# Criss-cross attention: keys and queries split a second time, in column lines

## The chip, the cores and the metric

The kernel runs on one core of one Trainium2 chip. The time is the device time of one execution in microseconds; of the kernel before there are three runs, with a median of 5821.42 us (5795.24 to 5822.66), and one profiled execution. The engines are named TensorE (PE in the profile; PEld is its weight load), VectorE (DVE), ScalarE (ACT), GpSimd (POOL) and SyncE (SP, which here only issues DMAs). Each engine takes its instructions in order, waits for counting semaphores included.

## The reference

Eight images of 512 channels and 96 x 96 pixels pass two layers, all in float32.

```python
# layer 0: every pixel attends to its row and its column
q = einsum('nchw,oc->nohw', x, wq) + bq          # 64 channels
k = einsum('nchw,oc->nohw', x, wk) + bk          # 64 channels
v = einsum('nchw,oc->nohw', x, wv) + bv          # 512 channels
e_row = einsum('ncyx,ncyi->niyx', q, k)          # 96 energies along the row
e_col = einsum('ncyx,ncix->niyx', q, k)          # 96 along the column, own pixel masked
attn = softmax(concatenate([e_row, e_col], axis=1), axis=1)
out = einsum('niyx,ncyi->ncyx', a_row, v) + einsum('niyx,ncix->ncyx', a_col, v)
x = gamma * out + x
# layer 1: subtract the channel means, whiten groups of 16 channels over all images
xn = x - mean(x, axis=(0, 2, 3))
dec = inverse(cholesky((1 - EPS) * cov(group) + EPS * eye)) @ group
```

## The kernel before

Every image goes through four stages, in a loop over the eight images on each engine. First 24 pieces of x are projected to queries and keys, 128 rows by 9216 pixels (`qk_raw`, in half of the tensor `att`). Then comes the **tile loop** of 36 tiles of 256 pixels, the stage that the change touches. Then the values, written to and read back from DRAM, are multiplied with the attention and added to x (aggregation, 24 groups of lines for each of four channel blocks), with the products for the covariance beside it. After the last image the covariance is factored, and a last pass whitens everything.

Queries and keys are held as a high and a low half-precision part: `qk_part` on ScalarE scales a piece (a sixth of the plane, 1536 pixels) to `qk_hi`, `qk_rest` on VectorE subtracts that from the scaled original to give `qk_lo`, and two DMAs on ScalarE's queue move the key halves to the partitions of the queries (`move_high`, `move_low`). An energy line is three matmuls of these parts. Pieces 0 to 3 are made before tile 2, pieces 4 and 5 in tiles 2 and 3.

A tile t of the loop does on TensorE: two half projections of values (`project_v`, 12 matmuls each); in tiles 2 to 13 one group of energies ahead of each half (`energies`, 8 lines, 24 matmuls), twelve row groups first, twelve column groups behind them; in tiles 19 to 34 three `turn_attention` of four transposes, which bring the normalized attention to the layout that the aggregation wants. Line 144 gives a column line as a view of the row-major plane, with a step of 96 elements.

The other engines in a tile: ScalarE casts the two halves of the next tile of x (`high_part`), takes the high part of the values out of PSUM (`values_high`), issues the store of the tile before (`store_v`, behind a wait for `values_low` of that tile), and makes exponentials or the high part of turned attention. GpSimd makes the low part of x (`low_part`), masks the column groups (`mask`), and scales attention for the turns (`stage`). VectorE makes `values_low`, the line maxima, differences and sums, `qk_rest` and `turned_low`. The chain from one half tile to the next is: project_v on TensorE, high_part on ScalarE, low_part on GpSimd, project_v. The order on each engine is written out by hand in one loop over t per engine. The tile numbers (`E_FIRST`, `S_TILE`, `F_TILE`, `T_FIRST`, `R_LOAD`, `R_BIAS`, `TPT`) say which tile starts what.

Of the kernel before, what the change touches and what calls it, by code (L numbers as in the profile page):

```python
# [8 lines left out]
def criss_cross_whitening_kernel(nc, x, wq_t, bq, wk_t, bk, wv_t, bv, gamma, out):  # L9
# [4 lines left out]
    ALU = mybir.AluOpType  # L14
    ACT = mybir.ActivationFunctionType
# [3 lines left out]
    N, C, H, W = x.shape  # L19
    P = 128  # L20
    HW = H * W
    D = wq_t.shape[1]
# [35 lines left out]
    E_FIRST = 2  # L58
    E_LAST = E_FIRST + NG
    S_TILE = E_LAST + 2  # L60
    F_TILE = S_TILE + 2
    T_FIRST = F_TILE + 1
    TPT = 3
    X_AHEAD = 2
    R_LOAD = S_TILE + 1
    R_BIAS = R_LOAD + 3
# [6 lines left out]
    assert T_FIRST + NTR // TPT == NT - 1 and NTR % TPT == 0 and R_BIAS + 2 * YP < NT and NG // QP == SUB  # L73
    BIASED = KC * YP
    SMALL = 6
    CHAIN0 = 5
# [14 lines left out]
    with ctx:  # L91
# [49 lines left out]

        def qk_line(part, o, l):
            grid = part[0:D, :].rearrange("p (y x) -> p y x", x=W)
            return grid[:, l, :] if o == 0 else grid[:, :, l]

# [237 lines left out]
        def _(pool):  # L383
# [11 lines left out]
            with pool.Fori(0, N) as n:  # L395
# [22 lines left out]
                for t in range(NT):  # L418
                    g = (t - E_FIRST) * 2 - NG
                    i = (t - T_FIRST) * TPT  # L420
                    if 0 < g <= NG:
                        mask(g - 1)
                    if t + 1 < NT:
                        low_part(t + 1, 0)
                    if 0 <= i < NTR and i + 2 < NTR:
                        stage(i + 2)
                    if 0 <= g < NG:
                        mask(g)
# [5 lines left out]
                    for v in (3, 4):  # L434
                        if 0 <= i and i + v < NTR:
                            stage(i + v)

        @block.scalar
        def _(act):
# [13 lines left out]
            with act.Fori(0, N) as n:  # L453
# [46 lines left out]

                def qk_part(i):
                    nc.scalar.activation(qk_hi[:, i * PX:(i + 1) * PX], qk_raw[:, i * PX:(i + 1) * PX],
                                         ACT.Identity, scale=qk_up).then_inc(qk_high, 1)
# [4 lines left out]
                def move_high(i):  # L508
                    act.wait_ge(qk_high, n * QP + (i + 1))
                    move(i, qk_hi, k_hi)  # L510

                def move_low(i):
                    act.wait_ge(qk_low, n * QP + (i + 1))
                    move(i, qk_lo, k_lo)
# [27 lines left out]
                for t in range(E_FIRST, NT):  # L542
                    e = (t - E_FIRST) * 2
                    i = (t - T_FIRST) * TPT
                    if 0 < e <= LINES:
                        exponentials(e - 1)
# [8 lines left out]
                    if e < LINES:  # L555
                        exponentials(e)
                    if 0 <= i < NTR:
                        turned_high(i)
                    if t - E_FIRST < 3:
                        move_low(t - E_FIRST + 3)  # L560
                    if t + 1 < NT:
                        high_part(t + 1, 1)
                    values_high(t)
                    if t - E_FIRST < 2:
                        move_high(t - E_FIRST + 4)
                    if 0 <= i < NTR:
                        turned_high(i + 1)
                        turned_high(i + 2)
                    if 0 <= t - R_BIAS < 2 * YP:
                        add_bias(*divmod(t - R_BIAS, YP))  # L570
# [51 lines left out]
        def _(dve):  # L622
# [25 lines left out]
            with dve.Fori(0, N) as n:  # L648
# [31 lines left out]

                def qk_rest(i):
                    dve.wait_ge(qk_high, n * QP + (i + 1))
                    nc.vector.scalar_tensor_tensor(qk_lo[:, i * PX:(i + 1) * PX], qk_raw[:, i * PX:(i + 1) * PX], qk_up,
                                                   qk_hi[:, i * PX:(i + 1) * PX], ALU.mult, ALU.subtract).then_inc(qk_low, 1)

# [47 lines left out]
                for t in range(E_FIRST, NT):  # L733
                    e = (t - E_FIRST) * 2
                    i = (t - T_FIRST) * TPT
                    values_low(t - 1)
                    if e < LINES:
                        line_max(e)
                        line_minus(e)
                    if 0 < e <= LINES:  # L740
                        line_sum(e - 2)
                    if e < LINES:
                        line_max(e + 1)
                    if 0 < e <= LINES:
                        line_sum(e - 1)
                    if e < LINES:
                        line_minus(e + 1)
                    if t - E_FIRST < 2:
                        qk_rest(t - E_FIRST + 4)
                    if t == S_TILE:  # L750
                        dve.wait_ge(stat_t, n * 2 + 1)
# [13 lines left out]
                    for v in (-2, -1, 0):  # L765
                        if 0 <= i + v < NTR:
                            turned_low(i + v)
# [96 lines left out]
        def _(pe):  # L864
# [18 lines left out]
            with pe.Fori(0, N) as n:  # L883
# [10 lines left out]
                def energies(e):  # L894
                    o, g = divmod(e, NG)
                    if e < NG and e % SUB == 0:
                        pe.wait_ge(qk_low, n * QP + (e // SUB + 1))
                        pe.wait_ge(keys_moved[e // SUB], n * 32 + 32)
                    if e == 1:
# [3 lines left out]
                    for r in range(R):  # L903
                        l = g * R + r
                        parts = ((qk_lo, k_hi), (qk_hi, k_lo), (qk_hi, k_hi))
                        for i, (q, k) in enumerate(parts):
                            last = nc.tensor.matmul(e_lines[e % 2][0:H, r, :], qk_line(q, o, l), qk_line(k, o, l), start=i == 0, stop=i == 2)
                    last.then_inc(lines_ready, 1)
# [30 lines left out]
                for t in range(NT):  # L939
                    e = (t - E_FIRST) * 2  # L940
                    i = (t - T_FIRST) * TPT
                    for q in range(SUB):
                        if 0 <= e < LINES:
# [109 lines left out]
```

## Time and profile before

| | us |
|---|---|
| median of three runs | 5821.42 |
| profiled execution | 5818.8 |
| its span, first to last instruction | 5817.1 |
| TensorE busy, matmuls | 5124.9 (88%) |
| VectorE busy | 3031.8 (52%) |
| ScalarE busy | 2055.6 (35%) |
| GpSimd busy | 1267.8 (22%) |
| mean granted TensorE clock | 0.919 |

Busy shares are means over stages with different limits, so a stage has to be looked at by itself; the rows further down do that for one image. The granted clock is a share of full speed.

### The profile page before, as it was taken

The numbers are of one execution on the slowest core, as the hardware profiler recorded it, in microseconds if no ns is written. First come the engines' busy times: TensorE is split into PE (matmuls) and PEld (weight loads), VectorE is DVE, ScalarE is ACT, GpSimd is POOL, SyncE is SP. The second block draws the span as 40 slices with busy tenths as digits, with TensorE's granted clock in tenths as the row PEclk, the third lists the DMA queues.
The fourth block names the chain that finished last, engine by engine and source line by source line (L and its number), as shares of the span: only waits on it lengthen the run. The fifth ranks groups of instructions, "written<-read, shape, count | busy, mean of one in ns | idle before, by whom it ended". The sixth has DMA issues, their size and how long they took to land.

```text
span 5817.1 us, 112173 instructions
## 1 busy us (share of the span) xinstructions
PE 5124.9 (88%) x41538; PEld 4072.8 (70%) x41538; DVE 3031.8 (52%) x3879; ACT 2055.6 (35%) x2847; POOL 1267.8 (22%) x1067
## 2 busy tenths in 40 slices
PE   8997999789988999799978998899978998777777
PEld 6877687777777687778777777768777777733333
DVE  6445654566355744565356644574456545543333
ACT  3242335233433335223523343333523352322222
POOL 1440036002520135003600253013500361000000
PEclk9898989889998989899988999898989998889999
DMA  6379836994589737983699558973799369979999
GB/s 218 120 213 278 260 106 210 263 282 154 181 217 270 230 110 211 280 274 104 210 245 276 178 167 211 283 234 104 217 275 284 102 204 240 284 291 428 428 428 405
DMA packets 854754, 1377.88 MB, mean 237 GB/s; under 512 B 41008, under 2 KB 729680, under 8 KB 822480
## 3 DMA queue, kind: packets, MB, share of 16 engines
q1 hardware_dynamic: 647536, 898.83, 54.2%
q10 hardware_dynamic: 206688, 471.95, 21.6%
q8 instruction: 337, 5.52, 0.4%
q14 instruction: 193, 1.58, 0.1%
HBM read 898.21 MB, written 453.55 MB: 232 GB/s over the span
## 4 chain that ended last, share of the span: by engine, by line
issue 66%; POOL 15%; DMA 11%; PE 6%; DVE 1%; SPq 1%; POOLq 0%; ACT 0%; ACTq 0%; DVEq 0%
DMA att<-y_dram 9%; POOL xs L398 8%; POOL pbuf L412 5%; POOL att L404 3%; PE bank L1014 2%; PE pair L1014 1%; DMA vbuf<-v_dram 1%; PE pair L966 1%; PE pair L891 1%; DMA xs<-v_dram 1%; PE misc L986 0%; SPq L330 0%; ACT vbuf L465 0%; PE bank L976 0%; SPq L311 0%
## 5 line engine op out<-in xcount | busy, mean ns | idle before, releaser
L891 PE MATMUL pair<-wv_hi,xs 128*128 128x512 f32 x4608 | 1648.5, 423 | 19.1 <-POOL xs L398 11.5
L398 POOL TENSOR_TENSOR xs<-xt,xs 128x512 fp32r<-128x512 f32 x576 | 790.8, 1374 | 3530.6 <-ACT xs L458 3529.9
L783 DVE SCALAR_TENSOR_TENSOR qk<-pair,cst,qk 128x768 f32<-128x768 f32 x768 | 781.3, 1017 | 761.7 <-PE pair L966 760.0
L891 PEld LDWEIGHTS pair<-wv_hi,xs 128*128 128x128 f32 x4608 | 922.5, 200 | 247.1 <-issue 27.3
L891 PE MATMUL pair<-wv_lo,xs 128*128 128x512 f32 x2304 | 949.0, 412 | 0.0
L653 DVE SCALAR_TENSOR_TENSOR vbuf<-pair,cst,vbuf 128x512 f16<-128x512 f32 x576 | 405.6, 746 | 788.8 <-ACT vbuf L465 788.8
L458 ACT CAST xs<-xt 128x512 fp32r<-128x512 f32 x576 | 379.3, 660 | 1207.0 <-PE pair L891 1168.3
L583 ACT ACTIVATE ytr<-bank,cst 128x512 f16<-128x512 f32 x384 | 262.9, 687 | 1039.6 <-PE bank L976 528.6
L922 PE MATMUL bank<-att,wqk 128*128 128x384 f32 x1536 | 516.4, 499 | 43.2 <-issue 43.2
L966 PE MATMUL pair<-att,vbuf 96*128 96x96 f16 x6144 | 359.3, 225 | 207.5 <-DMA vbuf<-v_dram 204.8
L891 PEld LDWEIGHTS pair<-wv_lo,xs 128*128 128x128 f32 x2304 | 463.8, 201 | 84.7
L966 PEld LDWEIGHTS pair<-att,vbuf 96*128 96x128 f16 x6144 | 326.9, 109 | 226.7 <-issue 202.7
L852 DVE TENSOR_SCALAR att<-pair,cst 128x384 f32<-128x384 f32 x384 | 237.2, 618 | 458.7 <-DMA out<-att 307.8
L922 PEld LDWEIGHTS bank<-att,wqk 128*128 128x128 f32 x1536 | 297.7, 195 | 251.4 <-issue 60.5
L966 PE MATMUL pair<-att,xs 96*128 96x96 f16 x6144 | 351.3, 221 | 122.8 <-DMA xs<-v_dram 110.0
L1014 PE MATMUL bank<-att,vbuf 128*128 128x384 f32 x720 | 312.9, 516 | 151.2 <-DMA att<-y_dram 150.4
L966 PEld LDWEIGHTS pair<-att,xs 96*128 96x128 f16 x6144 | 317.0, 107 | 149.4 <-issue 114.8
L700 DVE TENSOR_REDUCE xmax<-att 128x1536 f32 x192 | 332.2, 1750 | 154.5 <-DMA att<-x 115.4
L966 PE MATMUL pair<-att,xt 96*128 96x96 f16 x6144 | 357.1, 224 | 37.3 <-DMA xt<-v_dram 21.5
L607 ACT ACTIVATE att<-bank,cst 128x384 f32<-128x384 f32 x384 | 210.7, 579 | 486.9 <-DMA out<-att 385.8
L966 PEld LDWEIGHTS pair<-att,xt 96*128 96x128 f16 x6144 | 326.6, 109 | 53.3 <-issue 31.5
L488 ACT ACTIVATE qk<-qk,cst 128x1536 f32<-128x1536 f32 x192 | 297.5, 1574 | 181.2 <-DMA qk<-x 181.2
(138 smaller groups left out, 6705.8 us busy)
## 6 DMA issues: line engine op xcount, KB each, us to landing
att<-x SPq DMA_DIRECT2D x192, 768.0 KB, 5.7
xt<-x SPq DMA_DIRECT2D x288, 512.0 KB, 3.7
v_dram<-vbuf ACTq DMA_DIRECT2D x288, 512.0 KB, 4.9
qk<-x SPq DMA_DIRECT2D x192, 768.0 KB, 10.5
y_dram<-qk ACTq DMA_DIRECT2D x192, 768.0 KB, 8.4
out<-att ACTq DMA_DIRECT2D x128, 1152.0 KB, 19.1
att<-y_dram SPq DMA_DIRECT2D x120, 1152.0 KB, 17.8
xt<-v_dram SPq DMA_DIRECT2D x256, 384.0 KB, 9.2
```

The lines of the kernel that those rows point to most:

```text
L398: pool.tensor_tensor(xs[:, q, 1, :, :], xt[:, t % 2, :, q::SUB], xs[:, q, 0, :, :].bitcast(F32), ALU.subtract).then_inc(xs_lo, 1)
L412: pool.tensor_tensor(pstage[:, i % 2, :, :], att_lines[:, l:l + RT, :], factor[:, l:l + RT].unsqueeze(2).broadcast_to([H, RT, H]), ALU.mul ...
L458: nc.scalar.copy(xs[:, q, 0, :, :], xt[:, t % 2, :, q::SUB]).then_inc(xs_hi, 1)
L488: nc.scalar.activation(piece, piece, ACT.Identity, bias=out_bias[:, cc:cc + 1]).then_inc(biased, 1)
L583: nc.scalar.activation(ytr_slots[u][:, :, 0:P], turn_ps[u].rearrange("p (s c) -> p s c", c=P), ACT.Copy, scale=y_up).then_inc(bank_high, 1)
L653: last = nc.vector.scalar_tensor_tensor(vout[:, u, :, q, 1, :], pair[:, u, q, :].rearrange("p (k c) -> p k c", c=P), v_up, vout[:, u, :, q ...
L700: nc.vector.tensor_reduce(xmax[:, ds(j * QS + u, 1)], xq[:, u, :, :], AX.XY, ALU.max, apply_absolute_value=True).then_inc(x_seen, 1)
L783: nc.vector.scalar_tensor_tensor(dst, part, v_down, dst, ALU.mult, ALU.add).then_inc(pair_free, 1)
L891: last = nc.tensor.matmul(pair[:, t % 2, q, :], lhs, rhs, start=i == 0, stop=i == len(terms) - 1)
L922: last = nc.tensor.matmul(bank[:, u % 2, 0:TQ], wqk[:, k, :], xq[:, u, k, :], start=k == 0, stop=k == KC - 1)
L966: last = nc.tensor.matmul(agg_lines[a % 2][:, r, :], vin[v][0:H, r, vh * P:(vh + 1) * P], att_parts[:, a * R + r, ah, :], start=i == 0, st ...
L1014: nc.tensor.matmul(dst, wmat[:, cc, :], src[:, (2 * b + e) * FB:(2 * b + e + 1) * FB], start=True, stop=True).then_inc(fin_ready[e], 1)
```

## The change

The column energies no longer read a strided view. Once the row groups have read a piece, the same raw plane is scaled and split a second time, into the same tensors, but in column order: piece i then holds the columns 16i to 16i + 15, each as 96 neighbouring elements. The strided read moves from TensorE's operands to the one read by ScalarE (`qk_part(c, 1)`) and VectorE (`qk_rest(c, 1)`), and the keys are moved by DMA a second time. The column pieces are made in tiles 6 to 11, one a tile; the column groups follow in tiles 12 to 17 instead of 8 to 13. The later stages shift: statistics from tile 16 to 20, and the 48 turns from sixteen tiles of three to twelve tiles of four (tiles 23 to 34), two behind each half projection.

```diff
-    E_LAST = E_FIRST + NG
-    S_TILE = E_LAST + 2
+    C_SPLIT = E_FIRST + QP - 2
+    C_FIRST = C_SPLIT + QP
+    S_TILE = C_FIRST + QP + 2
     F_TILE = S_TILE + 2
     T_FIRST = F_TILE + 1
-    TPT = 3
+    TPT = 4
     X_AHEAD = 2
-    R_LOAD = S_TILE + 1
+    R_LOAD = S_TILE
...
+    def first_group(t):
+        if E_FIRST <= t < E_FIRST + QP:
+            return (t - E_FIRST) * 2
+        if C_FIRST <= t < C_FIRST + QP:
+            return NG + (t - C_FIRST) * 2
+        return None
...
-        def qk_line(part, o, l):
-            grid = part[0:D, :].rearrange("p (y x) -> p y x", x=W)
-            return grid[:, l, :] if o == 0 else grid[:, :, l]
+        raw_cols = qk_raw.rearrange("p (y x) -> p x y", x=W)
+
+        def qk_piece(part, i):
+            return part[:, i * PX:(i + 1) * PX].rearrange("p (l j) -> p l j", j=H)
+
+        def raw_piece(o, i):
+            lines = PX // H
+            return qk_piece(qk_raw, i) if o == 0 else raw_cols[:, i * lines:(i + 1) * lines, :]
+
+        def qk_line(part, l):
+            return part[0:D, l * H:(l + 1) * H]
...
+                def qk_part(i, o=0):
+                    if o == 1:
+                        act.wait_ge(lines_ready, n * LINES + (2 * i + 2))
+                    nc.scalar.activation(qk_piece(qk_hi, i), raw_piece(o, i), ACT.Identity, scale=qk_up).then_inc(qk_high, 1)
...
                     if 0 <= i < NTR:
                         turned_high(i)
+                        turned_high(i + 1)
                     if t - E_FIRST < 3:
                         move_low(t - E_FIRST + 3)
+                    if 0 <= c < QP:
+                        qk_part(c, 1)
+                    if 0 < c <= QP:
+                        move_low(c - 1, 1)
                     if t + 1 < NT:
                         high_part(t + 1, 1)
                     values_high(t)
...
+                    if 0 <= c < QP:
+                        move_high(c, 1)
                     if 0 <= i < NTR:
-                        turned_high(i + 1)
                         turned_high(i + 2)
+                        turned_high(i + 3)
...
+                def qk_rest(i, o=0):
+                    dve.wait_ge(qk_high, n * (2 * QP) + (o * QP + i + 1))
+                    nc.vector.scalar_tensor_tensor(qk_piece(qk_lo, i), raw_piece(o, i), qk_up,
+                                                   qk_piece(qk_hi, i), ALU.mult, ALU.subtract).then_inc(qk_low, 1)
...
+                    if 0 <= t - C_SPLIT < QP:
+                        qk_rest(t - C_SPLIT, 1)
...
                 def energies(e):
                     o, g = divmod(e, NG)
-                    if e < NG and e % SUB == 0:
-                        pe.wait_ge(qk_low, n * QP + (e // SUB + 1))
-                        pe.wait_ge(keys_moved[e // SUB], n * 32 + 32)
+                    if e % SUB == 0:
+                        pe.wait_ge(qk_low, n * (2 * QP) + (e // SUB + 1))
+                        pe.wait_ge(keys_moved[g // SUB], n * 64 + (o * 32 + 32))
...
                         project_v(t, q)
                         if 0 <= i < NTR:
-                            turn_attention(i + q)
-                    if 0 <= i < NTR:
-                        turn_attention(i + 2)
+                            turn_attention(i + 2 * q)
+                            turn_attention(i + 2 * q + 1)
```

On ScalarE a tile without energies or turns reads like this before (the whole of tile 17; L471 is the store, L458 the casts of the next tile, L465 the high part of the values; the wait for `pair_free` is the one for VectorE's `values_low`):

```order
L470 REGISTER_ALU
L471 ISA [waits pair_free]
L471 DMA v_dram<-vbuf 128x4x512
L455 REGISTER_ALU
L457 REGISTER_ALU [waits x_loaded0]
L458 CAST xs<-xt 128x512 [waits unit_read]
L457 REGISTER_ALU [waits x_loaded0]
L458 CAST xs<-xt 128x512 [waits unit_read]
L465 ACTIVATE vbuf<-pair,cst 128x2x4x128 [waits v_stored1,unit_read]
```

The same engine now, in tile 9, where a column piece is made (L489 is the store, L476 the casts, L522 the scaled copy of the column piece, L525 the moves of keys, L483 the high part of the values):

```order
L489 ISA [waits pair_free]
L489 DMA v_dram<-vbuf 128x4x512
L473 REGISTER_ALU
L475 REGISTER_ALU [waits x_loaded0]
L476 CAST xs<-xt 128x512 [waits unit_read]
L522 ACTIVATE qk<-att,cst 128x1536 [waits lines_ready]
L525 DMA qk<-qk 64x1536 [waits qk_low]
L475 REGISTER_ALU [waits x_loaded0]
L476 CAST xs<-xt 128x512 [waits unit_read]
L483 ACTIVATE vbuf<-pair,cst 128x2x4x128 [waits v_stored1,unit_read]
L528 REGISTER_ALU
L525 DMA qk<-qk 64x1536 [waits qk_high]
```

The copy and the move of the low part of the piece before stand between the two casts, and the move of the high part behind the values.

VectorE in tile 8 before, where the first column groups are (L653 is `values_low`, L662 the maxima, L668 the differences, L678 the sums of the row groups of tile 7):

```order
L653 SCALAR_TENSOR_TENSOR vbuf<-pair,cst,vbuf 128x4x128 [waits v_high]
L653 SCALAR_TENSOR_TENSOR vbuf<-pair,cst,vbuf 128x4x128
L661 REGISTER_ALU
L662 TENSOR_REDUCE stat<-bank 96x8 [waits lines_ready]
L668 TENSOR_TENSOR att<-bank,stat 96x768 [waits group_max]
L678 TENSOR_REDUCE stat<-att 96x8 [waits exp_done]
L661 REGISTER_ALU
L662 TENSOR_REDUCE stat<-misc 96x8 [waits lines_ready]
L678 TENSOR_REDUCE stat<-att 96x8 [waits exp_done]
L668 TENSOR_TENSOR att<-misc,stat 96x768 [waits group_max]
```

And now, in tile 8 and on into tile 9 (L680 is `values_low`, L705 the sums, L710 the subtraction of a column piece):

```order
L680 SCALAR_TENSOR_TENSOR vbuf<-pair,cst,vbuf 128x4x128 [waits v_high]
L680 SCALAR_TENSOR_TENSOR vbuf<-pair,cst,vbuf 128x4x128
L705 TENSOR_REDUCE stat<-att 96x8 [waits exp_done] x2
L709 REGISTER_ALU
L710 SCALAR_TENSOR_TENSOR qk<-att,cst,qk 128x1536 [waits qk_high]
L678 REGISTER_ALU
L680 SCALAR_TENSOR_TENSOR vbuf<-pair,cst,vbuf 128x4x128 [waits v_high]
```

The maxima and differences have left this tile, and each subtraction stands ahead of the next tile's `values_low`.

## Rows read from the trace of the kernel before

**Rows 1.** The page's 40 slices: granted TensorE clock, in tenths

```profile
PEclk9898989889998989899988999898989998889999
```

**Rows 2.** Windows of all engines: one image at tile borders, the last image's column tiles

```profile
core 0: us, PE busy (x) PEld busy (x) DVE busy (x) ACT busy (x) POOL busy (x), PEclk, DMA share, GB/s
716.78:729.53 12.75, 12.48 (x73) 10.01 (x73) 7.72 (x6) 9.77 (x10) 5.45 (x4) 1.00 0.45 118
729.53:771.10 41.57, 41.57 (x361) 33.26 (x361) 36.86 (x41) 22.81 (x27) 16.34 (x11) 1.00 0.56 173
771.10:880.93 109.83, 109.83 (x482) 91.53 (x481) 47.79 (x56) 27.21 (x34) 37.85 (x25) 0.80 0.21 68
880.93:910.59 29.66, 28.39 (x124) 22.37 (x123) 11.66 (x22) 12.99 (x18) 14.94 (x11) 1.00 0.79 239
910.59:1021.95 111.36, 107.69 (x577) 85.83 (x577) 45.27 (x78) 71.65 (x107) 79.76 (x80) 1.00 0.67 215
...
4575.59:4681.92 106.33, 106.33 (x483) 89.29 (x481) 47.80 (x56) 27.28 (x34) 37.82 (x25) 0.84 0.22 70
```

**Rows 3.** Windows of line 907 alone: one row group, two column groups (PE, PEld, clock)

```profile
736.67:737.87 1.20, 1.20 (x24) 1.15 (x24) 1.00 0.84 313
797.32:801.47 4.15, 4.15 (x24) 3.99 (x24) 0.91 0.13 29
805.92:810.08 4.16, 4.16 (x24) 4.00 (x24) 1.00 0.00 0
```

**Rows 4.** Timeline of VectorE, ScalarE, GpSimd, tiles 2 and 3 (start, duration, instruction, idle before)

```profile
731.01 1.40 DVE L653 SCALAR_TENSOR_TENSOR vbuf<-pair,cst,vbuf 128x512 f16<-128x512 f32 x2
...
732.58 0.38 ACTq L471 DMA_DIRECT2D v_dram<-vbuf  x1
733.01 1.58 ACT L502 ACTIVATE qk<-att,cst 128x1536 f16<-128x1536 f32 x1 [2.50 <-DVE vbuf L653]
734.30 0.47 ACTq L506 DMA_DIRECT2D qk<-qk  x1
734.50 0.63 ACT L458 CAST xs<-xt 128x512 fp32r<-128x512 f32 x1
...
736.03 2.10 DVE L683 SCALAR_TENSOR_TENSOR qk<-att,cst,qk 128x1536 f16<-128x1536 f32 x1
738.49 1.41 DVE L653 SCALAR_TENSOR_TENSOR vbuf<-pair,cst,vbuf 128x512 f16<-128x512 f32 x2 [0.35 <-ACT vbuf L465]
...
745.11 1.80 DVE L683 SCALAR_TENSOR_TENSOR qk<-att,cst,qk 128x1536 f16<-128x1536 f32 x1
...
745.82 2.27 POOL L398 TENSOR_TENSOR xs<-xt,xs 128x512 fp32r<-128x512 f32 x1 [1.82 <-ACT xs L458]
```

**Rows 5.** Lines 814 and 815: VectorE adds contiguous, and with one source transposed

```profile
L814 DVE TENSOR_TENSOR xt<-xt x1: 414/414/414, 5090.2 to 5090.2; 32x256 f32<-32x256 f32 x1
...
L815 DVE TENSOR_TENSOR xt<-xt x1: 577/577/577, 5090.7 to 5090.7; 32x256 f32<-32x256 f32 x1
```

**Rows 6.** Timeline of VectorE and TensorE around the turns of tile 23

```profile
940.97 1.01 DVE L688 SCALAR_TENSOR_TENSOR att<-bank,att 96x384 f16<-96x384 f32 x2
...
941.57 0.54 PE L914 MATMUL bank<-ident,pbuf 96*96 96x96 f32 x4 [0.23 <-DVE att L688]
...
944.71 0.82 PE L914 MATMUL bank<-ident,pbuf 96*96 96x96 f32 x8
945.32 0.48 PE L891 MATMUL pair<-wv_hi,xs 128*128 128x512 f32 x1
```

**Rows 7.** GpSimd's low part, mask and stage: min/median/max ns, first and last start

```profile
L398 POOL TENSOR_TENSOR xs<-xt,xs x576: 1290/1312/2830, 70.4 to 4823.0; 128x512 fp32r<-128x512 f32 x192
...
L404 POOL TENSOR_TENSOR att<-att,off_diag x96: 1814/1826/1861, 158.3 to 4684.7; 96x768 f32<-96x768 f32 x96
...
L412 POOL TENSOR_TENSOR pbuf<-att,stat x384: 817/827/842, 279.5 to 4821.1; 96x384 f32<-96x384 f32 x192
```

**Rows 8.** Window of all engines in the last pass

```profile
5180.00:5190.00 10.00, 7.17 (x21) 3.65 (x21) 2.68 (x6) 2.36 (x5) 0.00 (x0) 1.00 1.01 426
```

More of the change, by code:

```diff
@@ L418, in _ @@
                 for t in range(NT):
-                    g = (t - E_FIRST) * 2 - NG
+                    e, late = first_group(t), first_group(t - 1)
                     i = (t - T_FIRST) * TPT
-                    if 0 < g <= NG:
-                        mask(g - 1)
+                    if late is not None and late >= NG:
+                        mask(late + 1 - NG)
                     if t + 1 < NT:
                         low_part(t + 1, 0)
[L425 to L428, printed above, removed]
+                    for v in (2, 3):
+                        if 0 <= i and i + v < NTR:
+                            stage(i + v)
+                    if e is not None and e >= NG:
+                        mask(e - NG)
                     if t + 1 < NT:
@@ L433, in _ @@
                         stage(1)
-                    for v in (3, 4):
+                    for v in (4, 5):
                         if 0 <= i and i + v < NTR:
@@ L499, in _, with move_high, move_low @@
                             high_part(0, q)
-                def qk_part(i):
-                    nc.scalar.activation(qk_hi[:, i * PX:(i + 1) * PX], qk_raw[:, i * PX:(i + 1) * PX],
-                                         ACT.Identity, scale=qk_up).then_inc(qk_high, 1)
+                def qk_part(i, o=0):
+                    if o == 1:
+                        act.wait_ge(lines_ready, n * LINES + (2 * i + 2))
+                    nc.scalar.activation(qk_piece(qk_hi, i), raw_piece(o, i), ACT.Identity, scale=qk_up).then_inc(qk_high, 1)
                 def move(i, part, moved):
                     act.dma_start(moved[0:D, i * PX:(i + 1) * PX], part[D:2 * D, i * PX:(i + 1) * PX]).then_inc(keys_moved[i], 16)
-                def move_high(i):
-                    act.wait_ge(qk_high, n * QP + (i + 1))
+                def move_high(i, o=0):
+                    act.wait_ge(qk_high, n * (2 * QP) + (o * QP + i + 1))
                     move(i, qk_hi, k_hi)
-                def move_low(i):
-                    act.wait_ge(qk_low, n * QP + (i + 1))
+                def move_low(i, o=0):
+                    act.wait_ge(qk_low, n * (2 * QP) + (o * QP + i + 1))
                     move(i, qk_lo, k_lo)
@@ L542, in _ @@
                 for t in range(E_FIRST, NT):
-                    e = (t - E_FIRST) * 2
+                    e, late = first_group(t), first_group(t - 1)
                     i = (t - T_FIRST) * TPT
-                    if 0 < e <= LINES:
-                        exponentials(e - 1)
+                    c = t - C_SPLIT
+                    if late is not None:
+                        exponentials(late + 1)
                     store_v(t - 1)
@@ L554, in _ @@
                         high_part(t + 1, 0)
-                    if e < LINES:
+                    if e is not None:
                         exponentials(e)
@@ L679, in line_sum @@
                                             AX.X, ALU.add).then_inc(sums_done, 1)
[L681 to L684, printed above, removed]
+                def qk_rest(i, o=0):
+                    dve.wait_ge(qk_high, n * (2 * QP) + (o * QP + i + 1))
+                    nc.vector.scalar_tensor_tensor(qk_piece(qk_lo, i), raw_piece(o, i), qk_up,
+                                                   qk_piece(qk_hi, i), ALU.mult, ALU.subtract).then_inc(qk_low, 1)
                 def turned_low(i):
@@ L733, in _ @@
                 for t in range(E_FIRST, NT):
-                    e = (t - E_FIRST) * 2
+                    e, late = first_group(t), first_group(t - 1)
                     i = (t - T_FIRST) * TPT
                     values_low(t - 1)
-                    if e < LINES:
+                    if e is not None:
                         line_max(e)
                         line_minus(e)
-                    if 0 < e <= LINES:
-                        line_sum(e - 2)
-                    if e < LINES:
+                    if late is not None:
+                        line_sum(late)
+                    if e is not None:
                         line_max(e + 1)
-                    if 0 < e <= LINES:
-                        line_sum(e - 1)
-                    if e < LINES:
+                    if late is not None:
+                        line_sum(late + 1)
+                    if e is not None:
                         line_minus(e + 1)
@@ L764, in _ @@
                         nc.vector.tensor_copy(fac_c, fac_ps).then_inc(factors, 1)
-                    for v in (-2, -1, 0):
+                    for v in (-2, -1, 0, 1):
                         if 0 <= i + v < NTR:
@@ L906, in energies @@
                         for i, (q, k) in enumerate(parts):
-                            last = nc.tensor.matmul(e_lines[e % 2][0:H, r, :], qk_line(q, o, l), qk_line(k, o, l), start=i == 0, stop=i == 2)
+                            last = nc.tensor.matmul(e_lines[e % 2][0:H, r, :], qk_line(q, l), qk_line(k, l), start=i == 0, stop=i == 2)
                     last.then_inc(lines_ready, 1)
@@ L939, in _ @@
                 for t in range(NT):
-                    e = (t - E_FIRST) * 2
+                    e = first_group(t)
                     i = (t - T_FIRST) * TPT
                     for q in range(SUB):
-                        if 0 <= e < LINES:
+                        if e is not None:
                             energies(e + q)
```

## The prediction

> **What bounds the kernel now.** I read the slices of the page first, then a table of windows, then the chain of single instructions at the places found. The slices show a granted TensorE clock of 0.8 to 0.9 for most of the span [rows 1], so something in every image draws it down. The windows cut one image at its tile borders [rows 2]; in every window of the tile loop but one the clock is 1.00. The exception is 771.10:880.93, tiles 7 to 13, which hold the twelve column groups: 109.83 us at a clock of 0.80, with TensorE busy for all of it, VectorE for 47.79, ScalarE for 27.21, GpSimd for 37.85 and the DMA share at 0.21. TensorE alone bounds this stage. The five tiles before it carry two row groups each and take 41.57 us, 8.31 a tile. A tile without groups takes 5.7 us: the window of tiles 0 and 1 is 12.75, which holds two tiles and one group of 1.3 us ((8.31 - 5.7)/2).
>
> Why a column group is dear stands in three windows [rows 3]: 24 matmuls of a row group take 1.20 us, 24 of a column group 4.15 and 4.16, and the third of these ran at a granted clock of 1.00, as the first did. So the clock is not the cause. Same count, shape and output banks; what differs is that line 144 hands TensorE a column of the row-major plane, one element out of every 96, as weights and as moving operand. The low clock comes on top: of 109.83 us, 12 x 4.16 and 1.2 are groups, the other 58.7 are 14 half projections of 4.19 us, where at full clock one takes 2.85.
>
> The working is set against the profiled execution: 5818.8 us (span 5817.1 and 1.7 around it), 2.6 us under the median of the runs.
>
> **What goes.** In the changed kernel every group reads a contiguous line. Tiles 7 to 13 of before then cost 7 x 5.7 + 13 x 1.3 = 56.8 us (13, for the last row group lies in tile 7). Before they cost 109.83 in this image and 106.33 in the last [rows 2]; the mean is 108.1. Saved: 51.3 us an image. That the column tiles reach 8.3 us needs GpSimd's masks to fit: two low parts of 1.31 and two masks of 1.83 are 6.3 us of the 8.3 [rows 7], and in the row tiles GpSimd is busy for only 16.34 of 41.57. VectorE has the work it already does in the row tiles (36.86 of 41.57 busy, two second parts among it). I cost the masks at nothing; if that cover fails, 0.5 us in six tiles is 3 us an image.
>
> **What is moved.** 48 transposes go from sixteen tiles of three to twelve tiles of four. A tile of three takes 111.36/16 = 6.96 us [rows 2]. A fourth turn adds 0.31 (two turns from 944.71 to the projection at 945.32) [rows 6]. The first turn of a tile now waits 0.23 us for VectorE's second part, and VectorE makes two of these back to back in 1.01; a second turn right behind the first waits for the second of them, some 0.2 us more. So 12 x 7.48 + 4 x 5.7 = 112.6, against 111.36: a loss of 1.2 us an image. GpSimd has 2 x 1.31 + 4 x 0.83 = 5.9 us of the 7.5 in such a tile [rows 7]; should it fall behind (0.4 us a tile), it costs 5 us an image; without the second wait the loss is a gain of 1.2.
>
> **What is added.** Six scaled copies on ScalarE, six subtractions on VectorE, and twelve moves of keys on ScalarE's queue, in tiles 6 to 11. They are not hidden, since in-order queues tie them into a ring. ScalarE stops at store_v(t-1) until VectorE has ended values_low(t-1); then it issues the store, casts the next tile's first half, and copies the piece; VectorE's subtraction waits for the copy, and values_low(t) stands behind the subtraction. Behind the stopped store stand the next casts, which GpSimd and TensorE wait for. The first split shows each link [rows 4]: values_low ends at 732.41, ScalarE is free at 733.01 (0.60), the copy takes 1.58, the cast 0.63 (0.6 with overlap), the subtraction 1.80, values_low 1.40. With 0.05 for the hand-over the ring is 6.03 us with contiguous reads, little over a tile's 5.7.
>
> But the new copies read the plane by columns. No row of before shows ScalarE doing that. Lower bound: nothing, 1.58 and 1.80 as they are. Nearest row: VectorE adding 256 elements takes 414 ns with contiguous sources, 577 with one source transposed [rows 5], 0.64 ns an element; over 1536 elements 0.98 us. Upper bound: what TensorE pays, (4.16 - 1.20) us over 24 x 96 elements, 1.28 ns an element or 1.97 us. I take VectorE's own 0.98 for both engines. Also, a subtraction and a GpSimd low part that meet hold each other up: the one at 736.03 took 2.10 instead of 1.80, the low part at 745.82 took 2.27 and ended 1.2 us behind the subtraction [rows 4]. With 0.3 for that the ring is 6.03 + 1.96 + 0.3 = 8.3 us, 2.6 over a plain tile, and TensorE stands still for those 2.6. Walked through: tiles 6 and 7 still hide their pieces (ScalarE is busy for 22.81 of 41.57 us in row tiles, and TensorE has a finished tile's output to write beside the one being read); from piece 1 to piece 5 the ring closes four times, 4 x 2.6 = 10.4; tile 12 waits about 0.5 for the last one. I charge 11 us an image. The bounds: contiguous prices 4 x 0.3, so 1.5; TensorE's prices give a ring of 10.3, 4 x 4.6 + 0.5, so 19. The moves need no room of their own: 0.47 us of issue each, which runs on while ScalarE's engine works [rows 4], and a piece is wanted five tiles later.
>
> The Trainium skill has a rule against this change here: "Vector Engine (DVE) Microarchitecture Reference", section 5.2, says that VectorE streams at full rate only while neighbouring elements come in adjacent pairs, and gives 1.73 to 2.51 ns a column for single elements with a hop, by the size of the step, against 1.05. The trace's 0.64 ns extra is the low end of that; its high end would make a subtraction 3.8 us, by estimate, and the time 5540.
>
> **Sum.** 51.3 - 1.2 - 11 = 39.1 us an image, times 8 is 313; 5818.8 - 313 = 5506. Loads, aggregation, products and the last pass keep their order; the residual pieces and their biases move three tiles later together, so the distance from load to use stays.
>
> **Rivals.**
> *Cheap copies.* If the strided reads cost nothing, the ring nearly fits under TensorE: 51.3 - 1.2 - 1.5 = 48.6, times 8, gives 5430. For it: ScalarE and VectorE idle much in plain tiles (11.66 and 12.99 busy of 29.66). Against it: rows 5, and a column read tripled TensorE's price.
> *Dear ring.* Copies at TensorE's price: 51.3 - 1.2 - 19 = 31.1, and 5570. The same figure is reached by way of the clock: if TensorE's halts in tiles 8 to 12 bring it to the 0.80 of the column stretch, ten half projections take 1.34 more each, up to 13 us an image, part of it under the ring. Against the clock: in the last pass TensorE is busy for 7.17 of 10 us at a granted 1.00 [rows 8], and here it would be busy for 5.7 of 8.3. The skill's "TensorE: Matmul & The Clock Gate", section "HAM oscillation", tells of waits that bring the clock down again and again; the last pass does not show it at that share.
> *Slower than before.* The one mechanism is the ring: its four closings would have to eat 50 us, 12.5 each, a ring of 18.2 us. Copy and subtraction would take 6 us more each, 4 ns an element, three times TensorE's price. At 5 ns an element the ring is 21.7, 64 us are lost, and the time is 5818.8 + 8 x 14 = 5930. Nothing in rows 3 to 5 is near that.
> *The groups stay slow.* If contiguous operands did not bring 4.16 to 1.3, the costs alone would stand: 5818.8 + 8 x 12 = 5915. Against it is the pair of windows at clock 1.00.
>
> **Numbers.** Likeliest 5506, with 5460 to 5545 its own range: chance 0.58. Cheap copies (5400 to 5460) 0.16, dear ring (5545 to 5650) 0.22, slower by the ring 0.02, groups slow 0.02. The range that should hold 8 in 10 is 5425 to 5615: below, the cheap case; above, the dear ring with the masks' 3 and the turns' 4 us an image more (5626). About 0.5% (29 us) can be told from no change here; the cases under 5790 hold 0.95 or more, those within 29 us of before about 0.01, slower 0.04.
>
> **What will show it.** Right: column groups of about 1.2 us at clock 1.00; column tiles of 8.3; VectorE's column subtraction near 2.8 us, ScalarE's copy near 2.55; tiles 8 to 11 of about 8.3 with TensorE idle before a projection, released by GpSimd's low part; turn tiles near 7.5. Wrong: copies of 1.6 (cheap) or over 3.5 us (dear); a clock under 1.00 in tiles 8 to 12; column tiles over 8.6, with GpSimd's mask as the releaser.

## The result, and the profile after

The changed kernel takes 5522.84 us, the median of four runs (5504.69 to 5531.93); the kernel before takes 5822.04 (5795.24 to 5831.62, four runs). The ratio is 0.949 with an interval of 0.9456 to 0.9524. The forecast of 5506 lies 17 us below, inside its range. The profiled execution of after is the quickest of its four (5504.69, span 5503.0), so stages are compared with each other and whole times by medians.

The slices of the page (granted TensorE clock in tenths) still dip, as in [rows 1], in fewer slices: ten at 8 and one at 7, where before 16 were at 8:

```profile
PEclk9998999899988999799989998899989998899999
```

The windows of one image, cut at tile borders as in [rows 2], and the whole tile loop of this and of the last image. A border is the first projection of a tile, so the first energy group of a tile counts with the tile before. The stages are tiles 0 and 1; 2 to 6; 7 to 12, where the column pieces (made in tiles 6 to 11) are felt; 13 to 17 with the column groups; 18 to 22; and 23 to 34 with the turns:

```profile
core 0: us, PE busy (x) PEld busy (x) DVE busy (x) ACT busy (x) POOL busy (x), PEclk, DMA share, GB/s
679.59:692.37 12.78, 12.52 (x72) 10.00 (x72) 7.73 (x6) 9.77 (x10) 5.46 (x4) 1.00 0.45 117
692.37:733.90 41.53, 41.53 (x360) 33.27 (x361) 37.32 (x42) 25.21 (x28) 16.00 (x10) 1.00 0.57 174
733.90:786.79 52.89, 43.25 (x243) 33.22 (x241) 36.15 (x30) 32.67 (x29) 29.49 (x13) 0.94 0.53 155
786.79:827.02 40.23, 40.23 (x338) 32.29 (x337) 33.06 (x40) 19.38 (x24) 31.86 (x21) 1.00 0.44 144
827.02:856.80 29.78, 28.46 (x125) 22.47 (x124) 11.96 (x23) 12.84 (x17) 14.94 (x11) 1.00 0.86 268
856.80:946.34 89.54, 87.08 (x482) 68.24 (x481) 39.31 (x70) 61.14 (x94) 69.20 (x72) 1.00 0.67 211
679.59:952.08 272.49, 258.80 (x1635) 203.89 (x1635) 167.85 (x212) 164.49 (x202) 168.27 (x130) 0.99 0.60 184
4244.32:4516.15 271.83, 258.11 (x1635) 203.81 (x1635) 167.78 (x212) 164.48 (x202) 168.79 (x130) 0.99 0.60 185
```

The column stage runs at a granted 1.00 with TensorE busy throughout: 40.23 is four tiles of 8.3 and tile 17 with one group, 7.0. The only window with a lower clock and an idle TensorE is 7 to 12. Without stops it would take 39.4 (four groups of 1.3, one in tile 7, one in 11 and two in 12, and six times 5.7); it takes 52.89, so the second split costs 13.5 us an image. The loop took 305.17 + 5.7 for the last tile = 310.9 in this image before [rows 2]; in the last image it took this:

```profile
4521.31:4828.39 307.08, 302.44 (x1638) 245.36 (x1639) 151.65 (x206) 146.34 (x196) 155.66 (x130) 0.94 0.50 156
```

Now it takes 272.49 and 271.83. All eight loops of the two traces together give 294 us, 36.7 an image, against 299 between the medians.

TensorE's timeline shows the first column group of 24 matmuls, before 4.15 [rows 3] and now 1.27, and every stop of this window, each at the head of a half projection. In brackets stand the idle time and what ended it:

```profile
747.77 0.50 PE L920 MATMUL pair<-wv_hi,xs 128*128 128x512 f32 x1 [3.98 <-POOL xs L415]
...
756.46 0.50 PE L920 MATMUL pair<-wv_hi,xs 128*128 128x512 f32 x1 [1.31 <-POOL xs L415]
...
765.17 0.50 PE L920 MATMUL pair<-wv_hi,xs 128*128 128x512 f32 x1 [2.66 <-POOL xs L415]
...
773.88 0.50 PE L920 MATMUL pair<-wv_hi,xs 128*128 128x512 f32 x1 [1.34 <-POOL xs L415]
776.86 1.27 PE L936 MATMUL bank<-qk 64*96 64x96 f16 x24
...
782.64 0.50 PE L920 MATMUL pair<-wv_hi,xs 128*128 128x512 f32 x1 [0.35 <-POOL xs L415]
```

The first four restarts are 8.69, 8.71 and 8.71 us apart. What sets that period is in the timeline of the other three engines, the same places as [rows 4] (L489 store, L476 cast, L522 copy, L710 subtraction, L680 `values_low`, L415 low part, L495 an exponential):

```profile
737.98 0.38 ACTq L489 DMA_DIRECT2D v_dram<-vbuf  x1
738.54 0.65 ACT L476 CAST xs<-xt 128x512 fp32r<-128x512 f32 x1 [2.73 <-DVE vbuf L680]
739.71 0.94 ACT L495 ACTIVATE att<-att,cst 96x768 f32<-96x768 f32 x1 [0.52 <-DVE att L695]
740.56 3.17 ACT L522 ACTIVATE qk<-att,cst 128x1536 f16<-128x1536 f32 x1
...
744.35 3.37 POOL L415 TENSOR_TENSOR xs<-xt,xs 128x512 fp32r<-128x512 f32 x1 [3.77 <-ACT xs L476]
...
748.10 0.37 ACTq L489 DMA_DIRECT2D v_dram<-vbuf  x1
748.58 0.67 ACT L476 CAST xs<-xt 128x512 fp32r<-128x512 f32 x1 [2.47 <-DVE vbuf L680]
749.15 3.04 ACT L522 ACTIVATE qk<-att,cst 128x1536 f16<-128x1536 f32 x1
749.33 1.31 POOL L415 TENSOR_TENSOR xs<-xt,xs 128x512 fp32r<-128x512 f32 x1 [1.61 <-ACT xs L476]
752.22 3.08 DVE L710 SCALAR_TENSOR_TENSOR qk<-att,cst,qk 128x1536 f16<-128x1536 f32 x1 [2.58 <-ACT qk L522]
753.16 3.25 POOL L415 TENSOR_TENSOR xs<-xt,xs 128x512 fp32r<-128x512 f32 x1 [2.51 <-ACT xs L476]
755.21 1.41 DVE L680 SCALAR_TENSOR_TENSOR vbuf<-pair,cst,vbuf 128x512 f16<-128x512 f32 x2
756.78 0.38 ACTq L489 DMA_DIRECT2D v_dram<-vbuf  x1
757.34 0.66 ACT L476 CAST xs<-xt 128x512 fp32r<-128x512 f32 x1 [3.24 <-DVE vbuf L680]
```

From the store at 748.10 the work goes through cast, copy, subtraction and `values_low` to the store at 756.78 with no gap over 0.6: 8.68 us. GpSimd's low part of 1.31 takes 3.25 where it meets the subtraction; it ends at 756.41 and TensorE starts at 756.46. In tile 7, before the ring is in step, the distance is 10.12 (737.98 to 748.10): there an exponential, which waited for VectorE, stands between cast and copy.

The granted clock fell twice in this window, behind the two longest stops. These are the half projections after the stops of 3.98 and 2.66:

```profile
747.77:752.22 4.45, 4.45 (x12) 3.50 (x13) 1.88 (x3) 3.61 (x2) 1.31 (x1) 0.62 0.70 201
765.17:769.62 4.45, 4.45 (x13) 3.50 (x13) 0.15 (x1) 3.61 (x2) 1.31 (x1) 0.62 0.68 199
```

Each took 4.45 us, where one at a granted 1.00 takes 2.86 (from 738.05, the second of tile 7).

The lines by duration (min, median, max in ns) give the copies: six row pieces and six column pieces of one image on ScalarE, then the column pieces on VectorE.

```profile
L522 ACT ACTIVATE qk<-att,cst x6: 1566/1576/1577, 679.9 to 703.3; 128x1536 f16<-128x1536 f32 x6
...
L522 ACT ACTIVATE qk<-att,cst x6: 3038/3075/3175, 730.3 to 775.3; 128x1536 f16<-128x1536 f32 x6
...
L710 DVE SCALAR_TENSOR_TENSOR qk<-att,cst,qk x6: 2848/3064/3094, 733.4 to 778.4; 128x1536 f16<-128x1536 f32 x6
```

### The profile page after: what moved, and what is told of

Read it like the earlier page. It is cut to its first block, busy times and chain, and to the rows that moved or that the text cites. A ratio compares the mean times of both kernels' runs of the same rounds, so it can differ in the third digit from the quotient of the medians.

```text
span 5503.0 us, 112469 instructions
## 1 busy us (share of the span) xinstructions
PE 4764.1 (87%) x41538; PEld 3757.9 (68%) x41538; DVE 3160.7 (57%) x3927; ACT 2212.7 (40%) x2895; POOL 1369.1 (25%) x1067
## 4 chain that ended last, share of the span: by engine, by line
issue 61%; POOL 20%; DMA 12%; PE 6%; DVE 1%; SPq 1%; POOLq 0%; ACT 0%; ACTq 0%; DVEq 0%
POOL xs L415 11%; DMA att<-y_dram 9%; POOL pbuf L429 5%; POOL att L421 3%; PE bank L1042 2%; PE pair L1042 1%; DMA xs<-v_dram 1%; PE pair L994 1%; PE pair L920 1%; DMA vbuf<-v_dram 0%; PE misc L1014 0%; POOLq L414 0%; PE bank L1004 0%; SPq L347 0%; PE bank L943 0%
## 5 line engine op out<-in xcount | busy, mean ns | idle before, releaser
L415 POOL TENSOR_TENSOR xs<-xt,xs 128x512 fp32r<-128x512 f32 x576 | 891.4, 1549 | 3118.9 <-ACT xs L476 3118.0
L920 PE MATMUL pair<-wv_hi,xs 128*128 128x512 f32 x4608 | 1569.0, 406 | 98.1 <-POOL xs L415 90.4
L920 PEld LDWEIGHTS pair<-wv_hi,xs 128*128 128x128 f32 x4608 | 877.8, 190 | 320.5 <-POOL xs L415 121.7
L920 PE MATMUL pair<-wv_lo,xs 128*128 128x512 f32 x2304 | 911.3, 396 | 0.0
L680 DVE SCALAR_TENSOR_TENSOR vbuf<-pair,cst,vbuf 128x512 f16<-128x512 f32 x576 | 405.3, 745 | 576.9 <-ACT vbuf L483 576.9
L476 ACT CAST xs<-xt 128x512 fp32r<-128x512 f32 x576 | 377.4, 657 | 765.0 <-PE pair L920 579.4
L920 PEld LDWEIGHTS pair<-wv_lo,xs 128*128 128x128 f32 x2304 | 440.8, 191 | 78.3
L994 PE MATMUL pair<-att,xs 96*128 96x96 f16 x6144 | 368.9, 227 | 119.8 <-DMA xs<-v_dram 111.9
L994 PEld LDWEIGHTS pair<-att,xs 96*128 96x128 f16 x6144 | 335.6, 110 | 145.3 <-issue 112.6
L634 ACT ACTIVATE att<-bank,cst 128x384 f32<-128x384 f32 x384 | 223.1, 581 | 476.0 <-DMA out<-att 320.0
```

The source lines that it names most:

```text
L415: pool.tensor_tensor(xs[:, q, 1, :, :], xt[:, t % 2, :, q::SUB], xs[:, q, 0, :, :].bitcast(F32), ALU.subtract).then_inc(xs_lo, 1)
L476: nc.scalar.copy(xs[:, q, 0, :, :], xt[:, t % 2, :, q::SUB]).then_inc(xs_hi, 1)
L680: last = nc.vector.scalar_tensor_tensor(vout[:, u, :, q, 1, :], pair[:, u, q, :].rearrange("p (k c) -> p k c", c=P), v_up, vout[:, u, :, q ...
L920: last = nc.tensor.matmul(pair[:, t % 2, q, :], lhs, rhs, start=i == 0, stop=i == len(terms) - 1)
L994: last = nc.tensor.matmul(agg_lines[a % 2][:, r, :], vin[v][0:H, r, vh * P:(vh + 1) * P], att_parts[:, a * R + r, ah, :], start=i == 0, st ...
```

## The experiments

The theory: the gain is the stride taken from TensorE, and what is given back is the ring of copy, subtraction, `values_low` and store. Its rivals: the masks or the clock limit the column tiles; the stops come from the clock or from GpSimd's contention rather than from the ring. The kernels ran in two sets, beside the kernel before, whose medians there were 5816.93 and 5813.48 us. "Tiles 7 to 12" is the window of all engines from the first projection of tile 7 to that of tile 13, 52.89 in the changed kernel. All ratios are to the kernel before.

**Column energies without the stride, in the kernel before.**

```diff
-            return grid[:, l, :] if o == 0 else grid[:, :, l]
+            return grid[:, l, :]
```

> The kernel before, with one edit: a column group reads the row line of the same number, so all its operands are contiguous (the column energies are then those of rows). Nothing is added or moved. If the stride of TensorE's operands alone makes the column stage dear, tiles 7 to 13 take 56.8 us instead of 108.1, with a clock of 1.00, and the time is 5822 - 8 x 51.3 = 5412 us. If something else in the column stage limits it (the masks, the longer wait for the sums, the clock by itself), groups or tiles stay long and the time stays over 5700.

Measured 5408.47, ratio 0.9298 (0.9282 to 0.9313). Tiles 7 to 13, the window that took 109.83 [rows 2]:

```profile
719.44:776.29 56.85, 56.85 (x483) 45.61 (x481) 46.38 (x56) 27.60 (x34) 37.89 (x25) 1.00 0.40 131
```

TensorE is busy for all of it at a granted 1.00, and GpSimd's masks hide beneath it. The stride was the cause both of the long groups and of the low clock of that stretch: only the operands' step was changed.

**The second split with contiguous reads, in the changed kernel.**

```diff
-            return qk_piece(qk_raw, i) if o == 0 else raw_cols[:, i * lines:(i + 1) * lines, :]
+            return qk_piece(qk_raw, i)
```

> The changed kernel, with the second copy and the second subtraction reading the plane in row order (the column pieces then hold rows). All instructions, waits and moves stay. Theory of the ring of store, cast, copy, subtraction and low part: with copies of 1.58 and subtractions of 1.82 instead of 3.10 and 3.05 the ring shrinks from 8.7 to about 6.1 us, and the 13.4 us that tiles 7 to 12 take over their plain price shrink to 1.5 to 3 an image: 5430 to 5440 us. If the added instructions and moves as such cost the 13.4 us, whatever they read, it stays over 5490.

Measured 5427.0, ratio 0.9342 (0.932 to 0.9363). The window of tiles 7 to 12, and two stores on ScalarE's queue:

```profile
721.11:761.94 40.83, 40.13 (x242) 30.77 (x241) 28.53 (x30) 24.87 (x28) 23.04 (x14) 1.00 0.71 213
```
```profile
743.77 0.38 ACTq L489 DMA_DIRECT2D v_dram<-vbuf  x1
...
749.84 0.38 ACTq L489 DMA_DIRECT2D v_dram<-vbuf  x1
```

With the same instructions at the same places the ring is 6.07 (the prediction put the contiguous ring at 6.03), and 1.4 of the 13.5 us remains (1.5 in the prediction's cheap case). The strided reads cost 12.1 us an image; that the work is there at all costs little.

**Two halves of that.** ScalarE alone contiguous, then VectorE alone:

```diff
-                    nc.scalar.activation(qk_piece(qk_hi, i), raw_piece(o, i), ACT.Identity, scale=qk_up).then_inc(qk_high, 1)
+                    nc.scalar.activation(qk_piece(qk_hi, i), raw_piece(0, i), ACT.Identity, scale=qk_up).then_inc(qk_high, 1)
```

> The changed kernel, with ScalarE's second copy alone reading the plane in row order (the high parts then hold rows); VectorE's subtraction still reads columns. The ring loses 1.53 us of its 8.7, so four periods lose 6 us an image and the time is about 5475. If VectorE's subtraction and GpSimd's wait for it set the period, and not the sum around the ring, less than 2 us an image go and the time stays over 5505.

```diff
-                    nc.vector.scalar_tensor_tensor(qk_piece(qk_lo, i), raw_piece(o, i), qk_up,
+                    nc.vector.scalar_tensor_tensor(qk_piece(qk_lo, i), raw_piece(0, i), qk_up,
```

> The changed kernel, with VectorE's second subtraction alone reading the plane in row order (the low parts are then wrong); ScalarE's copy still reads columns. If the period is a sum around the ring, it loses the 1.1 to 1.2 us that the stride adds to the subtraction, 4.6 us an image, and the time is about 5486; with the 55 us that ScalarE's part alone gave this makes the 96 us that both gave. If the two are not in one chain, the shares do not add up: near 5523 or near 5470.

Measured 5467.67, ratio 0.9398 (0.9383 to 0.9414), and 5466.87, ratio 0.9401 (0.9382 to 0.942). The windows of tiles 7 to 12, of the first kernel and of the second:

```profile
728.67:775.38 46.71, 40.23 (x242) 30.79 (x240) 35.54 (x30) 24.77 (x28) 30.92 (x14) 1.00 0.62 185
```
```profile
727.23:773.99 46.76, 40.19 (x242) 30.78 (x240) 29.00 (x30) 32.60 (x29) 24.19 (x14) 1.00 0.62 183
```

Each half gives 6.2 or 6.1 of the 12.1, and they add up, as links of one ring do. Both did better than expected. ScalarE's is its price: four closings at 1.5 us. VectorE's subtraction is 1.24 shorter (3.06 to 1.82), 5.0 over four closings. The other 1.1 us lies in the first stop, as the subtraction and TensorE's restarts of the second kernel show:

```profile
L710 DVE SCALAR_TENSOR_TENSOR qk<-att,cst,qk x6: 1817/1819/1821, 726.8 to 766.0; 128x1536 f16<-128x1536 f32 x6
...
738.87 0.50 PE L920 MATMUL pair<-wv_hi,xs 128*128 128x512 f32 x1 [1.74 <-POOL xs L415]
746.40 0.50 PE L920 MATMUL pair<-wv_hi,xs 128*128 128x512 f32 x1 [1.59 <-POOL xs L415]
```

The period is 7.53, down by 1.2; the stop in tile 8 is 1.74 instead of 3.98, down by 2.2, since two subtractions stand ahead of it: behind that of tile 6 the first cast of tile 7 comes 1.2 sooner in its tile, and the low part beneath that of tile 7 is 1.0 shorter (2.38 for 3.37). The stop of 0.35 in tile 12 is gone.

The clock is no cause of its own here. In the first of the two kernels tile 8 took 8.4 us at a granted 1.00 in four images and 9.7 to 10.0 at 0.83 to 0.85 in the other four, behind equal stops of 2.64 to 2.67; yet the windows of tiles 7 to 12 differ by less than 0.5. Against the 46.71 at 1.00 above stands one of the others:

```profile
1316.63:1363.71 47.08, 41.50 (x242) 32.00 (x240) 35.55 (x30) 24.65 (x28) 29.49 (x14) 0.96 0.62 184
```

**The ring opened.** The store of the tile before moves behind the second cast in tiles 6 to 11:

```diff
-                    store_v(t - 1)
+                    if not 0 <= c < QP:
+                        store_v(t - 1)
...
                         high_part(t + 1, 1)
+                    if 0 <= c < QP:
+                        store_v(t - 1)
                     values_high(t)
```

> The changed kernel, with ScalarE's store_v(t-1) of tiles 6 to 11 moved behind the second cast, so that the copy no longer waits for the values_low that stands behind the subtraction before it. No duration changes. If the ring is what costs, the four periods fall from 8.7 to some 6.3 us (copy, casts, values and issue on ScalarE), and the time to about 5450. If the sum of work does (GpSimd held by the subtraction, ScalarE's 3.1 us copy), the periods stay over 8 and the time over 5498.

Measured 5475.28, ratio 0.9419 (0.9397 to 0.944): a gain on the changed kernel, but a miss by 25 us. The window of tiles 7 to 12:

```profile
732.19:779.34 47.15, 40.62 (x242) 32.33 (x241) 36.30 (x30) 32.84 (x29) 25.89 (x13) 0.96 0.64 186
```

and the two stops of TensorE that are left:

```profile
746.10 0.50 PE L923 MATMUL pair<-wv_hi,xs 128*128 128x512 f32 x1 [4.02 <-POOL xs L415]
...
761.37 0.50 PE L923 MATMUL pair<-wv_hi,xs 128*128 128x512 f32 x1 [2.50 <-POOL xs L415]
```

Tile 9 takes 5.4 us now, so the even period of 8.7 is gone: the wait for the store was a link. That is worth 5.7 of the 13.5 us; 7.8 stay. Tile 8's stop stays as long as it was, 4.02 against 3.98, so that one does not need the ring. ScalarE and GpSimd in tile 7 of this kernel show what it is:

```profile
738.03 0.94 ACT L495 ACTIVATE att<-att,cst 96x768 f32<-96x768 f32 x1 [2.12 <-DVE att L698]
...
738.88 3.16 ACT L522 ACTIVATE qk<-att,cst 128x1536 f16<-128x1536 f32 x1
...
742.66 4.66 POOL L415 TENSOR_TENSOR xs<-xt,xs 128x512 fp32r<-128x512 f32 x2 [5.36 <-ACT xs L476]
```

ScalarE waits 2.12 us for VectorE's difference of the last row groups, which stands behind the first piece's subtraction, and the copy stands behind that. Copy, second cast and subtraction come late, and two low parts are held beneath the subtraction. Two more edits follow from it.

**The copy first.** On top of the edit before, the copy moves ahead of the exponentials:

```diff
                         high_part(t + 1, 0)
+                    if 0 <= c < QP:
+                        qk_part(c, 1)
                     if e is not None:
...
-                    if 0 <= c < QP:
-                        qk_part(c, 1)
```

> The kernel with the store behind the copy (5475 us), and in tiles 6 and 7 the copy also ahead of the exponentials of the same tile, which wait for VectorE. The copy of tile 7 then ends some 4 us sooner, and the low part of tile 8 starts before the subtraction instead of being held by it. If that hold makes the one stop of 4.0 us in tile 8, the stop goes and the time is about 5445. If VectorE's lag behind the row tiles makes it, the stop stays or moves a tile on, and the time stays over 5465.

Measured 5454.59, ratio 0.9388 (0.9372 to 0.9403); the interval overlaps a little with that of the edit before, so the 20 us between them are likely rather than firm. The stop in tile 8 shrank, to 2.72 in the image read, and did not go; the time lies between the two that were expected, so the late copy is a part of that stop and not all of it.

**The subtraction in two halves**, so that GpSimd can get in between them; alone, and on top of the last edit:

```diff
-                    nc.vector.scalar_tensor_tensor(qk_piece(qk_lo, i), raw_piece(o, i), qk_up,
-                                                   qk_piece(qk_hi, i), ALU.mult, ALU.subtract).then_inc(qk_low, 1)
+                    half = PX // H // (1 + o)
+                    for h in range(1 + o):
+                        part = slice(h * half, (h + 1) * half)
+                        last = nc.vector.scalar_tensor_tensor(qk_piece(qk_lo, i)[:, part, :], raw_piece(o, i)[:, part, :], qk_up,
+                                                              qk_piece(qk_hi, i)[:, part, :], ALU.mult, ALU.subtract)
+                    last.then_inc(qk_low, 1)
```

> The changed kernel, with each column subtraction cut into two instructions of eight lines. If GpSimd's low part is held for as long as one instruction of VectorE runs, it gets in between the halves: its longest duration falls from 3.4 to about 2.8 us and TensorE's stops behind it shrink by up to 1.4 us. But the ring then carries the low part between the halves, up to 1.3 us more a period: by the ring 5523 to 5565, not faster. If GpSimd's wait sets the period and not the ring, the time falls by 4 x 1.4 us an image to about 5480.

Alone it measured 5558.3, ratio 0.9562 (0.9546 to 0.9578): slower than the changed kernel. Its window of tiles 7 to 12, and VectorE, GpSimd and the stores in a tile of the ring:

```profile
738.66:796.49 57.83, 45.43 (x243) 34.25 (x241) 41.69 (x36) 31.33 (x28) 20.71 (x13) 0.91 0.50 148
```
```profile
754.94 0.37 ACTq L489 DMA_DIRECT2D v_dram<-vbuf  x1
...
759.07 4.07 DVE L713 SCALAR_TENSOR_TENSOR qk<-att,cst,qk 128x768 f16<-128x768 f32 x2 [2.58 <-ACT qk L522]
759.67 2.14 POOL L415 TENSOR_TENSOR xs<-xt,xs 128x512 fp32r<-128x512 f32 x1 [2.19 <-ACT xs L476]
...
764.62 0.38 ACTq L489 DMA_DIRECT2D v_dram<-vbuf  x1
```

GpSimd's low part falls from 3.25 to 2.14 us, and VectorE's two halves stretch from 3.08 to 4.07. The low part is what TensorE waits for, and the subtraction is a link of the ring; the ring grows to 9.68 and the kernel gets slower. This is the sharpest evidence that the ring's length sets the time and not the low part's own: the low part got shorter and the time longer. Contention is not absent; it counts by what it adds to a link.

> The same as the run with the copy first, and each column subtraction in two halves. With no ring, the halves can only help: the 2.5 us stop in tile 10, where the low part is held for 3.4 us, shrinks by 1 to 1.5 us; about 10 us less than the run with the copy first, some 5435. If GpSimd is held through both halves, the two runs are equal.

With the ring open the same halves help: 5434.56, ratio 0.9353 (0.9337 to 0.9369), below the 0.9388 without them and the 0.949 of the changed kernel. The window of its tiles 7 to 12, and its longest stop:

```profile
727.14:770.51 43.37, 39.93 (x242) 30.91 (x241) 40.98 (x36) 32.31 (x28) 24.50 (x13) 1.00 0.71 212
```
```profile
742.24 0.49 PE L927 MATMUL pair<-wv_hi,xs 128*128 128x512 f32 x1 [2.14 <-DVE vbuf L683]
```

In this image 4.0 of the 13.5 us are left, the clock is at 1.00, and at its longest stop TensorE now waits for VectorE, which is busy for 40.98 of 43.37. In two of the eight images the clock still fell behind that stop (0.96 over the window), and tiles 7 to 12 took 44.3 and 44.4.

## Why the prediction was right, and where it was off

- **The stride.** Forecast 51.3 us an image, from 56.8 for tiles 7 to 13 without it; measured 56.85 when it alone was taken away. The claim of [rows 3] that the pattern and not the clock made the groups slow holds.
- **The masks**, costed at nothing: right. The column tiles take 8.3 us with TensorE busy throughout.
- **The turns.** Twelve tiles of four take 89.54 and four plain tiles 22.8, together 112.3 against 111.36 [rows 2]: a loss of 1.0, forecast 1.2.
- **The ring.** Its links and the contiguous 6.03 came as forecast; "I charge 11 us an image" measured 13.5. By TensorE's restarts, three periods of 8.70 are 9.0 over plain tiles, the first stop is 3.98, and tile 12 loses 0.4; the prediction had 3 x 2.6, 2.6 and 0.5. Of the excess 1.2 is the mis-sized period, "6.03 + 1.96 + 0.3 = 8.3". It is longer by 0.4 through ScalarE: "I take VectorE's own 0.98 for both engines" made its copy 2.55, and it takes 3.07, 0.98 ns an element more than the contiguous one, where VectorE pays 0.67 (2.85 at its shortest against 1.82). Another 1.4 is the first stop, which was taken for a closing like the others. In tile 7 the copy stood behind an exponential and its wait (0.94 and 0.52), and the stop stayed when the ring was opened. That "tiles 6 and 7 still hide their pieces" was read from ScalarE's idle share and not from what stands in its queue.
- **The sum.** 51.3 - 1.0 - 13.5 = 36.8 an image; the loops say 36.7. The excess of 2.5 in the ring is 20 us over eight images, 18 with what the turns gave back, and the medians miss by 17. That these agree is in part luck. The two profiled spans differ by 314 (5817.1 and 5503.0), 1 us from the forecast 313, though the loops give only 294: another 19 went between the loops, 2270 us over the seven stretches from one image's last projection to the next image's first, and now 2251. There the prediction put nothing ("Loads, aggregation, products and the last pass keep their order"). Most of it is the aggregation, over seven images 1614 us before, 1611 with the column energies' stride alone removed, and 1595 to 1605 in the changed kernel and the seven made from it; single images spread from 224 to 234 in all of them. Whether this is a gain of the change or the spread of executions was not tried.
- **The rivals.** Cheap copies are excluded by the 3.07 of the copy and the 3.06 of the subtraction. Of the dear ring its second road, the clock, was seen in part: it fell behind the stops of 3.98 and 2.66, to 0.62 over a half projection, and not behind those of 1.31 and 1.34. The comparison with the last pass by busy share did not foresee that. It cost little, since the ring and not TensorE set the period. The slow groups and the 18 us ring did not occur.

The rule of the Trainium skill that spoke against the change ("Vector Engine (DVE) Microarchitecture Reference", section 5.2: 1.73 to 2.51 ns a column where elements stand apart) agrees with the measurement at its low end: 2.85 us over 1536 elements is 1.86 ns each at a step of 96 words. The Trainium skill has the high end for both sources, or the destination, at a step of 24 words, which none of the copies and subtractions here has.

What stays open: how the 4.0 us that the best kernel still loses divide between VectorE's load and the contention with GpSimd was not tried.

## What to carry to other kernels

A strided read need not stay with the engine that sets the time: on TensorE the stride cost 51 us an image, on the two engines beside it 12, even though these close a ring. Before adding work to an engine that looks idle, follow its queue: a wait for a store's source, placed ahead of the next tile's first cast, closes a ring whose period every added instruction lengthens, however low the busy shares. And look for the ring before cutting an instruction to let a neighbour in: that helped by some 20 us with the ring open and cost some 35 with it closed.

## What was new of the hardware

- ScalarE pays more for a strided read than VectorE: 1536 float32 at a step of 96 elements take 3.07 us instead of 1.58 (0.98 ns an element), VectorE 2.85 instead of 1.82 (0.67).
- GpSimd's low part, a subtraction of two SBUF tensors, took 1.31 us alone and 3.25 to 3.59 where it met VectorE's column subtraction, which also reads two operands from SBUF; it ended some 1.1 us behind that one. Where the subtraction was cut in two it got in between the halves (2.14), and then VectorE paid (4.07 for 3.08). Beneath `values_low`, with one operand in PSUM, the low part was not held: at 787.48 it took 1.31, and `values_low` ran from 787.40 to 788.81.
- After TensorE's idle 3.98 and 2.66 us the granted clock was 0.62 on the mean of the next half projection, so for most of it at the lower of its two levels, 1.2 GHz; after the stops of 1.31 and 1.34 it was 1.00. The same length of stop went both ways: with ScalarE's copy contiguous, tile 8's stop of 2.64 to 2.67 was followed by 1.00 in four images and by 0.63 to 0.65 in the other four.
